# Context-key moves one unit later, and eight expert-weight loads in two bundles instead of eight single places

**Trace summary.** How to read it: one execution, slowest core, us unless ns; L and a number is a source line. 1 busy time by engine, 2 the same in 40 slices (tenths; PEclk the granted TensorE clock), 3 DMA queues, 4 the chain that set the end, 5 groups by cost and what they waited for, 6 DMA issues and landing times.

```text
span 80.8 us, 2088 instructions; the slowest of 8 cores (79.4 to 80.8 us)
## 1 busy us (share of the span) xinstructions
PE 71.7 (89%) x722; PEld 48.5 (60%) x722; DVE 57.7 (71%) x133; ACT 46.2 (57%) x112; POOL 32.9 (41%) x81
## 2 busy tenths in 40 slices
PE   3999997999797798889999999999999999999800
PEld 1315673754474365455565664575599999999700
DVE  5970877966679249999596997996018894977760
ACT  1403655427466864156679787988995514978100
POOL 7895668866933517777305574002000020002020
PEclk9999999999999999999999999999999999999995
DMA  0989400036004310031331522300000000000011
GB/s 15 242 233 279 159 1 0 1 133 259 9 0 90 121 55 8 0 120 47 95 113 35 108 78 75 130 9 1 0 8 0 0 0 0 0 8 0 0 32 32
DMA packets 3593, 5.05 MB, mean 62 GB/s; under 512 B 992, under 2 KB 1504, under 8 KB 3584
## 3 DMA queue, kind: packets, MB, share of 16 engines
q1 hardware_dynamic: 3392, 4.84, 20.3%
q10 hardware_dynamic: 192, 0.08, 0.4%
HBM read 3.71 MB, written 0.13 MB: 47 GB/s over the span
## 4 chain that ended last, share of the span: by engine, by line
issue 38%; PE 24%; DVE 22%; POOL 8%; ACT 4%; POOLq 1%; ACTq 0%
DVE neg_max L1081 14%; PE ps_score L427 5%; PE ps_score L457 4%; PE ps_key L472 3%; POOL q_spread L338 3%; POOL rstd L309 3%; PE ps_key L574 3%; POOL probs L358 2%; DVE q_cross L1058 2%; ACT probs L833 2%; PE ps_x L523 1%; ACT q_hi L826 1%; PE ps_x L565 1%; PE ps_u L494 1%; PE ps_score L436 1%
## 5 line engine op out<-in xcount | busy, mean ns | idle before, releaser
L1081 DVE TENSOR_REDUCE neg_max<-ps_score 128x4 fp32r<-128x2048 f32 (+2 forms) x16 | 26.0, 1626 | 5.1 <-PE ps_score L457 4.8
L833 ACT ACTIVATE probs<-ps_key 128x512 f32<-128x512 f32 x44 | 24.6, 596 | 6.4 <-PE ps_key L472 5.6
L309 POOL TENSOR_TENSOR rstd<-var_eps,minus_half 128x1 f32<-128x1 f32 x6 | 3.3, 552 | 27.3 <-DVE var_eps L1103 27.2
L472 PE MATMUL ps_key<-q_spread,k_cross 128*128 128x512 f32 x32 | 12.7, 460 | 0.0
L338 POOL TENSOR_SCALAR q_spread<-q_cross 32x128 fp32r<-32x128 f32 x32 | 9.3, 291 | 7.4 <-issue 3.9
L494 PE MATMUL ps_u<-probs,v_cross 128*32 128x128 f32 x256 | 9.9, 278 | 0.1
L604 PE MATMUL ps_score<-x2T,w 128*128 128x128 f32 x64 | 8.6, 276 | 0.0
L358 POOL TENSOR_SCALAR_AFFINE_SELECT probs<-probs 128x512 f32<-128x512 f32 x8 | 5.8, 729 | 6.6 <-ACT probs L833 6.5
L494 PEld LDWEIGHTS ps_u<-probs,v_cross 128*32 128x32 f32 x256 | 6.1, 109 | 3.6 <-issue 1.6
L604 PEld LDWEIGHTS ps_score<-x2T,w 128*128 128x128 f32 x64 | 7.9, 192 | 0.0
L323 POOL TENSOR_SCALAR q_spread<-q_own 32x256 fp32r<-32x256 f32 x16 | 6.4, 398 | 3.2 <-DVE q_own L1049 1.9
(11 more groups left out here) (126 smaller groups left out, 112.1 us busy)
## 6 DMA issues: line engine op xcount, KB each, us to landing
w<-w_dram SPq DMA_DIRECT2D x8, 256.0 KB, 3.5
k_cross<-kc_hi SPq DMA_DIRECT2D x2, 256.0 KB, 2.4
cross_pack<-cross_pack_dram SPq DMA_DIRECT2D x1, 384.0 KB, 6.1
x_pack<-x_pack_dram SPq DMA_DIRECT2D x1, 256.0 KB, 3.3
ctxT_in<-ctx_dram SPq DMA_DIRECT2D x1, 256.0 KB, 5.2
w_k_cross<-w_k_cross_dram SPq DMA_DIRECT2D x1, 256.0 KB, 5.5
k_cross<-ones SPq DMA_DIRECT2D x1, 256.0 KB, 4.4
q_spread<-max_rows SPq DMA_DIRECT2D x16, 2.0 KB, 1.7
```

Of the source, the lines that this page charges most:

```text
L472: mm(ps_key[:, KEY_BANK[s], :], (k_cross if u.cross else k_own)[:, u.j, u.order[c] * P:(u.order[c] + 1) * P], q_spread[:, u.t, u.j, :], st ...
L833: nc.scalar.activation(probs[:, s % PROB_BUFS, :], ps_key[:, KEY_BANK[s], :], ACT.Exp, scale=SCALE)\
L1081: v.tensor_reduce(out=neg_max[:, u.n, 0:ROW:MAX_STEP], in_=ps_score[:, :, 0:u.keys], axis=AX.X, op=ALU.max, negate=True).then_inc(max_read, 1)
```

**Starting point.**

- time, median of 2 runs: 83.46 us (83.43 to 83.49)
- profiled execution: 82.71 us, span 80.8 us on the slowest core (79.4 to 80.8 us)
- TensorE matmul busy: 71.7 us (89%)
- VectorE busy: 57.7 us (71%)
- ScalarE busy: 46.2 us (57%)
- moves of maxima: 16, 2 KB each, median 1.7 us from issue to landing
- loads of w: 8, 256 KB each, median 3.5 us from issue to landing
- TensorE from 53 to 60 us: 7.00 of 7.00 us busy
- TensorE's waits for a move of maxima: 0.2 us, once

**Reference program.**

```python
x = layernorm(x + self_attn(x))          # 16 heads of 8, causal, keys and values through a latent of 32
x = layernorm(x + cross_attn(x, ctx))    # 16 heads of 8, 512 context keys, no mask
# experts: 8, hidden 256, the best 2 of a softmax gate
h = square(relu(einsum('td,edh->teh', x, W1)))
y = einsum('teh,ehd->ted', h, W2)
x = layernorm(x + einsum('te,ted->td', combine, y))
```

**Change tried.** Units are counted from 0; 0 to 7 are own, 8 to 15 cross. The three key copies went behind the moves of units 1, 2 and 3; now they go behind those of units 2, 3 and 4. The eight weight loads went one each behind units 6 to 13; now six (all of w1 and half of w2) go behind unit 7 and the last two behind unit 9. The pieces are the same, and so are the waits of their readers.

```diff
-KEYS_AFTER = UNITS[1:4]
-W1_AFTER, W2_AFTER = UNITS[6:10], UNITS[10:14]
-W1_PIECE, W2_PIECE = E * HID // len(W1_AFTER), E // len(W2_AFTER)
+KEYS_AFTER = UNITS[2:5]
+W_PIECES = [(w, piece) for w in (1, 2) for piece in range(4)]
+W_AFTER = {UNITS[OWN_UNITS - 1]: W_PIECES[:6], UNITS[OWN_UNITS + 1]: W_PIECES[6:]}
+W1_PIECE, W2_PIECE = E * HID // 4, E // 4
...
-                if u in W1_AFTER:
-                    piece = W1_AFTER.index(u)
-                    cols = slice(piece * W1_PIECE, (piece + 1) * W1_PIECE)
-                    sp.dma_start(w1[:, cols], w1_d[:, cols]).then_inc(w1_in, 16)
-                if u in W2_AFTER:
-                    piece = W2_AFTER.index(u)
-                    experts = slice(piece * W2_PIECE, (piece + 1) * W2_PIECE)
-                    sp.dma_start(w2[:, experts, :, :], w2_d[:, experts, :, :]).then_inc(w2_in, 16)
+                for w, piece in W_AFTER.get(u, ()):
+                    if w == 1:
+                        cols = slice(piece * W1_PIECE, (piece + 1) * W1_PIECE)
+                        sp.dma_start(w1[:, cols], w1_d[:, cols]).then_inc(w1_in, 16)
+                    else:
+                        experts = slice(piece * W2_PIECE, (piece + 1) * W2_PIECE)
+                        sp.dma_start(w2[:, experts, :, :], w2_d[:, experts, :, :]).then_inc(w2_in, 16)
```

More of the change, by code:

```diff
@@ L597, in hidden @@
                 if n == 0:
-                    pe.wait_ge(w1_in, 16 * len(W1_AFTER))
+                    pe.wait_ge(w1_in, 16 * 4)
                     pe.wait_ge(max_read, len(UNITS))
@@ L611, in expert_out @@
                 if n == 0:
-                    pe.wait_ge(w2_in, 16 * len(W2_AFTER))
+                    pe.wait_ge(w2_in, 16 * 4)
                 if n >= len(ps_expert):
```

**Effect.** The edit cost 3.8% of the run time.

The changed kernel takes 87.39 us (median of 11 runs, 85.87 to 88.33), the kernel before in the same comparison 83.38 us (10 runs, 82.77 to 83.91). The ratio is 1.0376, with a 95% interval of 1.0306 to 1.0446: slower. The ratio leaves out executions in which one die ran at a lower clock; most executions of the changed kernel are of that kind, and the lower clock is in part an effect of the change, so the medians of all runs stand beside it.

What follows compares the result with a forecast made beforehand. The prediction took the engines, not the transfers, to bound the kernel: VectorE's maxima and the exponentials, then TensorE all but full from 40 us. It summed 83.46 - 0.1 + 0.1 to 83.4 us, between 82.9 and 84.1 us.

Steps and rivals of the forecast that it cites:

- The key copies are worth nothing, 0 to 0.1 us: Own unit 2: later key copies send its move of maxima about 1.2 us sooner, gaining 0 to 0.1 us.
- the wait of 0.17 us: Second scores of own unit 2 wait 0.17 us for their move of maxima; claimed to go away, worth almost nothing.
- Six pieces take 6.3 us: Weights issued from 26.1 us: 1.57 MB at 251 GB/s, about 1.5 us until data flows, ending near 33.9 us.
- Behind the last piece the move may land 0.2 to 0.4 us later: Move of cross unit 0, issued at 33.16 us, lands 0.2 to 0.4 us later; 0 to 0.2 us lost.
- the slack: Before cross unit 0's later scores: they wait for VectorE until 35.97 us, taking up about 0.25 us.
- The rival of the prediction: Six pieces drain at 35 us or later, first cross unit 1 to 2 us late, end 85.2 us; chance 0.05.
- The margin: Cross unit 0's move, issued at 33.16 us with 1.7 us of flight, has 0.14 us to spare before scores at 35.00 us.
- the sum: Whole kernel: 83.46 us less 0.1 for the keys plus 0.1 for the weights, near 83.4 us.

**Why the prediction was wrong.**

The main cause: six weight loads of 256 KB were issued in one bundle shortly before the small transfer that carries the softmax maxima of the first cross-attention unit. That transfer then landed 2.7 to 5.4 us after its issue in place of 1.7 us, and TensorE waited 0.65 to 3.39 us for it. On six of eight cores its clock then stood at half for three to seven us. With the weights at their new places and the key copies at their old ones the kernel took 87.51 us, as slow as the whole change (87.39 us); with only the key copies moved it took 83.19 us against 83.34 us. With four weight pieces in the bundle in place of six, the first cross unit's wait was at most 0.32 us and the time 84.63 us.

On the slowest core the loss of 4.8 us (span 80.7 to 85.5 us) has three parts. A transfer reports in 16 completions and has landed with the last. Behind the weights, the move's first 15 were in only at 36.66 us, 1.8 us after the second scores began before (34.85 us). The last completion came 1.0 us later, at 37.67 us. And from the start of the scores (37.72 us) to the end the core needed 47.8 us in place of 45.8 us, with the clock at half for nearly seven us of them. The prediction had all three near nothing.

Point by point:

- *The key copies are worth nothing, 0 to 0.1 us.* Right. With them moved alone the ratio was 0.9945 (0.9894 to 0.9996), and the wait of 0.17 us that went away was replaced by one of 0.16 us for the exponential before.
- *Six pieces take 6.3 us at the 251 GB/s of the start, with 1.5 us until data flows, so they end near 33.9 us.* This is the first step that failed. The six pieces took 7.2 to 9.9 us from their first bytes to their last (218 to 159 GB/s) and ended at 33.3 to 36.7 us, later than 33.9 us on six of eight cores. On the core that was slowest, the first piece was issued at 25.9 us, data flowed from 28.0 us, and the last bytes came at 36.1 us. The prediction took one rate, from another stage, for eight cores, and the metric is the slowest core. Why the rate is lower here than at the start, where all eight cores load as well, has not been tried.
- *Behind the last piece the move may land 0.2 to 0.4 us later, and the slack takes that up.* This is the second step that failed. The move landed 1.0 to 2.1 us after the last weight bytes. Even on the core whose weights were in earliest, at 33.34 us and so before the forecast 33.9 us, it took 2.70 us in place of 1.65 us and TensorE waited 0.65 us. Nor was it a matter of the move's place in one queue: issued from the scalar engine's queue, it still landed 3.4 to 4.8 us after its issue, and the kernel took 87.33 us. The Trainium skill, in "DMA: Bandwidth & Descriptors", section "Issuing engines are not separate DMA queues", says that transfers from all issuing engines end up on the same 16 DMA engines; the run with the other queue agrees.
- *What holds the last part of the move.* On all eight cores 15 of the 16 completions were in 0.6 us after the last weight bytes or sooner. The last one came 1.10 to 1.18 us after the end of a 16 KB packet of the instruction queue. In the kernel before, this packet was through before it could hold the move; behind the bundle it ended 1.2 to 4.8 us later, core by core. With four pieces in the bundle, a later move with no weights under way but such a packet in its flight took 3.13 us. So the timing points at this packet for the last 0.4 to 1.7 us, though no run shifted it by itself. The Trainium skill, in "DMA: Bandwidth & Descriptors", section "Queues, rings and completion order", says that the semaphore's increment is written only after every earlier write of that DMA engine, across its queues. The trace fits this, though it does not name the engine of a packet.
- *A full TensorE cannot make up for a late start.* The rival of the prediction said this, with weights that end at 35 us or later, a start 1 to 2 us late and a time of 85.2 us, and it had 1 chance in 20. It had the right beginning and too small a size: the start was 2.87 us late on the slowest core, and the clock was not in it. The margin that it was weighed against was 0.14 us, and the end of the weights rested on one rate.
- *The clock.* It was not in the sum at all. In the profiled execution the granted clock went from 1.00 to 0.50 (2.4 to 1.2 GHz) after TensorE had stood idle for 2.00 us or more on six cores, and stayed at 1.00 on the two that waited 0.65 and 1.51 us. That is no fixed line: with the move on the other queue a core that waited 2.05 us kept the clock, and with only the weights moved one that waited 1.90 us lost it. On the slowest core it cost 2.0 us against the kernel before: the time from the first cross scores to the end rose from 45.8 us (80.7 - 34.85) to 47.8 us. The run with ten idle matmuls in the wait shows that the clock costs time of its own: a core with the same late start, 37.69 us, kept the clock at 1.00 and ended at 83.1 us in place of 85.5 us. The Trainium skill, "TensorE: Matmul & The Clock Gate", section "Part 1: The HAM clock gate", describes the two levels and says that the low one is the default which activity lifts; the trace agrees with both levels.

**What to carry to other kernels.**

A small transfer on the critical path can pay for every large one that is still under way when it is issued, from whatever queue. Count the bytes issued before it, take the rate from the slowest core in the worst window and not from a mean, and let the bytes end some 2 us before it must land: up to 2.1 us passed here between the last weight bytes and the landing. Look for the packets of the instruction queue as well, which the large loads push back. At one such move, one 256 KB load ahead of it came with a wait of at most 0.4 us in the kernel before and 1.1 us with the key copies moved, a pair with up to 1.6 us, and six with up to 3.4 us (3.9 us with only the weights moved). Where the wait falls on a TensorE that is full afterwards, add the clock: the cores that lost it needed 46.4 to 47.9 us from the first cross scores to the end, and those that started late and kept it 45.3 to 45.5 us.

**What the runs showed of the hardware.**

- The rate of the same six loads differed by core within one execution: they ended at 33.3 us at 218 GB/s (core 4) and at 36.7 us at 159 GB/s (core 3). Busy DMA engines do not mean a certain rate: between 30 and 32 us core 1 had 125 GB/s at a share of 1.03, and between 34 and 36 us 280 GB/s at 0.78.
- A transfer of 2 KB from the scalar engine's queue, issued 2.5 us before the weights of the other queue had arrived, landed 1.7 us after them.
- The last of a 2 KB transfer's 16 completions came 1.10 to 1.18 us after the end of a 16 KB packet of the instruction queue on all eight cores of the changed kernel, while its distance from the last weight bytes varied from 1.0 to 2.1 us.
- With full clock, the cores that started the cross units late needed 45.3 to 45.5 us from there to the end, some 0.4 us less than before (45.8 to 46.2 us). Why has not been tried.
